# Score and maxima matmuls of a sparse attention, issued by column groups of 32

## The edit

Each maxima matmul and each score matmul of up to 128 stationary columns is written as up to four matmuls of at most 32 stationary columns, each writing its own quarter of the partitions of the same bank, with the same moving operand. The semaphore is raised by the last of them. `weigh` is not touched.

```diff
                             for hd in range(HEADS):
-                                full(pe.matmul(bank()[0:s.P, 0:size],
-                                               queries(n)[0:3 * DH, hd, qt * s.P:(qt + 1) * s.P],
-                                               K[s.index][0:3 * DH, b, hd, k0:k0 + size], start=True, stop=True))
+                                w = bank()
+                                for a in range(0, s.P, 32):
+                                    e = min(a + 32, s.P)
+                                    mm = pe.matmul(w[a:e, 0:size],
+                                                   queries(n)[0:3 * DH, hd, qt * s.P + a:qt * s.P + e],
+                                                   K[s.index][0:3 * DH, b, hd, k0:k0 + size], start=True, stop=True)
+                                full(mm)
                                 yield
...
                     for j in range(2):
                         hd = 2 * pair + j
-                        mm = pe.matmul(ps[0:rows, 2 * slot + j, 0:s.QC],
-                                       K[s.index][0:3 * DH + 2, b, hd, kt * 128:kt * 128 + rows],
-                                       queries(n)[0:3 * DH + 2, hd, :], start=True, stop=True)
+                        for a in range(0, rows, 32):
+                            mm = pe.matmul(ps[a:a + 32, 2 * slot + j, 0:s.QC],
+                                           K[s.index][0:3 * DH + 2, b, hd, kt * 128 + a:kt * 128 + a + 32],
+                                           queries(n)[0:3 * DH + 2, hd, :], start=True, stop=True)
                     mm.then_inc(scores_ready, 1)
```

## The program it belongs to

```python
Q = (f @ qw + qb).reshape(B, N, NUM_HEADS, d).transpose(0, 2, 1, 3)
...
scores = jnp.einsum('bhnd,bhmd->bhnm', Q, K) / jnp.sqrt(jnp.float32(d))
_, idx = jax.lax.top_k(scores.mean(axis=2), k)
sV = jnp.take_along_axis(V, idx[..., None], axis=2)
ss = jnp.take_along_axis(scores, idx[:, :, None, :], axis=3)
aw = jax.nn.softmax(ss, axis=-1)
o = jnp.einsum('bhnk,bhkd->bhnd', aw, sV)
```

## Baseline

| what | value |
|---|---|
| median time (3 runs, 2777.02 to 2878.88) | 2779.39 us |
| profiled execution: its span | 2776.8 us |
| TensorE matmul busy | 2468.5 us (89%) |
| TensorE weight load busy | 1048.7 us (38%) |
| VectorE busy | 1796.6 us (65%) |
| ScalarE busy | 1237.5 us (45%) |
| `attend`, 440 to 640 us: matmul / VectorE / ScalarE busy of 200 us | 193.75 / 149.83 / 120.81 us |
| `attend`, 440 to 640 us: granted clock of TensorE | 1.00 of full speed |
| max reductions on VectorE (L1469), each | 606 ns, x1488 |

### One profiled run, no edit

One profiled execution on the slowest core, in us unless ns is written; L12 is line 12 of the kernel. 1 busy time (PEld: TensorE's weight loads), 2 busy tenths in 40 slices (PEclk: granted clock), 3 DMA queues, 4 the chain that ended last, 5 costly groups with the idle time before them and its releaser, 6 DMA issues. The chain is left out here.

```text
span 2776.8 us, 44515 instructions; the slowest of 8 cores (2767.1 to 2776.8 us)
## 1 busy us (share of the span) xinstructions
PE 2468.5 (89%) x17455; PEld 1048.7 (38%) x17455; DVE 1796.6 (65%) x3754; ACT 1237.5 (45%) x1726; POOL 314.6 (11%) x335
## 2 busy tenths in 40 slices
PE   2998799999999887999999997889999997679799
PEld 0654223322236442322222444323322224334598
DVE  7367777777724686777776156877777742664764
ACT  0244356656643442656566335436656660202122
POOL 1241100000003310000000033100000000014100
PEclk9556799999985587999999756989999998779999
DMA  2000000000000000000000000000000002100132
GB/s 74 1 1 1 16 13 14 8 10 10 6 1 1 1 10 11 13 10 12 10 9 3 1 1 1 13 11 14 10 9 10 10 1 64 43 1 1 43 99 62
DMA packets 51122, 43.48 MB, mean 16 GB/s; under 512 B 19703, under 2 KB 45562, under 8 KB 50362
## 3 DMA queue, kind: packets, MB, share of 16 engines
q1 hardware_dynamic: 48898, 39.01, 5.3%
q10 hardware_dynamic: 2016, 1.64, 0.2%
HBM read 26.06 MB, written 0.29 MB: 9 GB/s over the span
## 5 line engine op out<-in xcount | busy, mean ns | idle before, releaser
L672 ACT ACTIVATE step_room<-ps,factors 128x768 f32<-128x768 f32 (+2 forms) x876 | 770.8, 882 | 629.2 <-PE ps L961 625.3
L1469 DVE TENSOR_REDUCE max_parts<-ps 128x1 f32<-128x512 f32 (+3 forms) x1488 | 850.8, 606 | 294.0 <-PE ps L922 285.3
L978 PE MATMUL ps<-step_room,V 128*32 128x384 f32 (+4 forms) x3504 | 722.4, 491 | 12.7 <-ACT step_room L672 7.4
L982 PE MATMUL ps<-step_room,ones 128*32 128x384 f32 (+4 forms) x3504 | 722.4, 491 | 0.0
L922 PE MATMUL ps<-K,kv_big 96*128 96x512 f16 (+3 forms) x1488 | 543.1, 372 | 46.6 <-DVE max_parts L1469 20.2
L961 PE MATMUL ps<-kv_big,K 98*128 98x384 f16 (+2 forms) x1752 | 425.5, 324 | 11.3 <-DMA kv_big<-shift 11.3
L922 PEld LDWEIGHTS ps<-K,kv_big 96*128 96x128 f16 (+2 forms) x1488 | 145.7, 100 | 570.5 <-DVE max_parts L1469 455.0
L978 PEld LDWEIGHTS ps<-step_room,V 128*32 128x32 f32 (+3 forms) x3504 | 127.0, 108 | 285.1 <-issue 205.3
L961 PEld LDWEIGHTS ps<-kv_big,K 98*128 98x128 f16 (+2 forms) x1752 | 164.5, 103 | 183.5 <-issue 99.8
L1458 DVE TENSOR_SCALAR step_room<-places,place 72x128 f16<-72x128 f16 (+12 forms) x624 | 201.7, 379 | 25.5 <-PE ps L901 23.2
L576 POOL TENSOR_TENSOR O<-O,sums 128x384 f32<-128x384 f32 (+2 forms) x54 | 48.4, 896 | 1465.2 <-DVE sums L1500 1465.2
(11 more groups left out here) (283 smaller groups left out, 2559.4 us busy)
## 6 DMA issues: line engine op xcount, KB each, us to landing
kv_big<-q_high SPq DMA_DIRECT2D x288, 24.0 KB, 1.8
filt<-in_phi SPq DMA_DIRECT2D x64, 108.0 KB, 2.6
m_in<-in_m_plus SPq DMA_DIRECT2D x16, 256.0 KB, 3.0
m_in<-in_m_minus SPq DMA_DIRECT2D x16, 256.0 KB, 3.4
kv_big<-q_low SPq DMA_DIRECT2D x144, 24.0 KB, 1.8
x<-in_x SPq DMA_DIRECT2D x2, 1152.0 KB, 10.8
up_w<-in_up SPq DMA_DIRECT2D x1, 2304.0 KB
kv_big<-q_high SPq DMA_DIRECT2D x96, 18.0 KB, 1.8
```

The lines of the kernel that those rows point to most:

```text
L672: act.activation(probs[0:rows, slot, :, 0:s.QC], ps[0:rows, 2 * slot:2 * slot + 2, 0:s.QC], ACT.Exp, scale=factors[0:rows, 2:3]).then_inc( ...
L978: pe.matmul(ps[DH * j:DH * (j + 1), 4 + pair, 0:s.QC], V[s.index][0:rows, b, kt, hd * DH:(hd + 1) * DH], probs[0:rows, slot, j, 0:s.QC], s ...
L982: mm = pe.matmul(ps[64 + DH * j:64 + DH * (j + 1), 4 + pair, 0:s.QC], ones[0:rows, 0:DH], probs[0:rows, slot, j, 0:s.QC], start=kt == 0, s ...
L1469: free(dve.tensor_reduce(max_parts[0:s.P, place_, hd * s.QT + qt, k:k + 1], bank()[0:s.P, 0:size], AX, ALU.max))
```

## Measured

New time over old: 0.947, so faster.

The kernel got faster: its time is 0.947 of that of before (95% interval 0.943 to 0.951).

What follows compares the result with a forecast made beforehand. The prediction took TensorE to bound the kernel where the change acts. From 2779 us it took 166 us of gaps and added 49 us of issue, giving 2662 us; it forecast 2660 us, range 2605 to 2745.

Steps and rivals of the forecast that it cites:

- TensorE bounds attention: In the tabled stretch of attention, TensorE is busy 193.75 of 200 us at full clock, and the exponential waits for the scores.
- gaps stand at the borders of weigh: Between maxima and weigh 0.09 us, between weigh's second pass and the next maxima 0.10 us; both should go.
- The size of the gaps: At weigh's two borders, 0.19 us in each of 876 attention steps, 166 us saved in all.
- The charge for issuing four times as many matmuls: On TensorE, 0.015 us for each group of four, 3.7 groups a step, 49 us added in all.
- The strongest way to the other side: Split groups run partly one after the other, 0.1 us per group: 324 us added, 2937 us; slower by over 2%: 0.13.
- Nearly all on the path: Nearly all of the summed change in attention, from 2779 to 2662 us, was to reach the kernel's time.
- VectorE rising to about 85% busy: In the tabled stretch of attention, VectorE rises from 75% and gives back a few us in waits for maxima banks.

## Looking back

### Why the prediction was right, and which terms were off

The main cause, shown: TensorE paid about 0.115 us each time that the width of the stationary weights changed between 32, 64 and full from one matmul to the next, and the change gave nearly all matmuls of attention weights of at most 32 columns. In the same step of attention (one block of keys for one pair of heads and one chunk of queries), with two maxima matmuls of 512 columns beside it, four changes of width gave 1.87 us (only the scores split), two gave 1.65 us (the kernel before) and none gave 1.41 us (the whole change). The kernel before paid it twice in nearly every one of 876 steps, entering and leaving the four 32-column matmuls that weigh V. Full width is not only 128 columns: before, a maxima matmul started 0.16 us after the last score matmul of 128 columns, whether it had 72, 96 or 128 columns (medians).

Point by point:

- That TensorE bounds attention, and that gaps stand at the borders of weigh because the new weights aren't loaded under the stream that still runs: right. Before, weigh's weight loads began with its matmuls; after, 0.22 us ahead of them. The Trainium skill states the rule in "TensorEngine Tiling (Array Packing)", Key Properties: "Changing tiling mode (not just tile) drains the TensorE". By that rule the gap should follow every passage between full width, 64 and 32 columns, and the runs agree: with the maxima alone in 32 columns the gaps moved to both sides of the scores and the profiled span was 2755.6 us against 2776.8; with 64 columns beside weigh's 32 (maxima of the small grids in 32) they stayed, at 2789.5 us.
- The size of the gaps, put at 0.19 us a step, 166 us in all: too small. The step fell from 1.64 to 1.41 us, by 0.23 us. The prediction took each of the two passes of weigh as a stream of 0.34 us; after the change a pass took 0.32 us, so that 2 x 0.02 us of the gaps had been counted as stream. At 0.23 us the term would be 876 x 0.23 = 201 us.
- The charge for issuing four times as many matmuls, 0.015 us for each group of four, 49 us in all: there was none. A group of four started its successor after 0.22 us (512 columns) as the single matmul had, and two groups of scores after 0.33 us as two matmuls had. The strongest way to the other side, groups that run partly one after the other, did not happen for the same reason.
- "Nearly all on the path": not quite. 201 us were removed and the attention of the three layers got 147 us shorter. About 25 us went to the exponential on ScalarE, which the prediction left out of the path after the change: in steps without maxima it became what weigh waits for, and these steps fell only from 1.21 us to 1.00 and 1.18 us in turn. With half of the exponential left out they fell to 0.97 us and the kernel from 2630.3 to 2604.8 us. The 33 steps in which a transpose stands beside the scores kept their changes of width, 1.38 us before and 1.37 after (medians), and the 33 with a full-width output projection gained only 0.10 us on average, where 0.23 us had been counted for each. What is left of the 54 us wasn't told apart.
- VectorE rising to about 85% busy and giving back a few us: it rose from 72% to 81% over the same stretch of a layer's attention. TensorE's waits for it at the maxima went from 20.2 to 23.0 us, and those for the exponential at weigh from 7.4 to 16.7 us.

So the mechanism was right, and that the forecast of 2660 us came as near to 2630 us as it did was partly luck: the charge of 49 us that wasn't there and the 35 us of gaps not seen made it too slow by 84 us, and the 54 us that didn't reach the end made it too fast.

### What to carry to other kernels

Where matmuls with stationary weights of different column width (32, 64, full) alternate on TensorE, look in the timeline at whether the weight load of one starts under the stream of the last or only at its end; if it waits, count the changes of width and make the widths equal. Convert every matmul of the alternation or none: the scores alone made this kernel 3.9% slower, and pieces of unequal width inside one product (64 and 32) cost changes of their own and run one after the other. When TensorE's step gets shorter, follow next the chain through the other engines and back: here exponential, weigh, scores and the wait for the next exponential took 2.17 us for two steps, more than the 2 x 0.98 us that TensorE needs for them, though the exponential alone (0.88 us on average) is shorter than a step.

### What the runs showed of the hardware that was not expected

- Four f16 matmuls of 32 columns with the same moving data ran as fast as one of 128: 0.22 us for 512 moving columns and 0.33 us for two tiles of 384, with no cost for the fourfold number of loads and matmuls that the timeline could show.
- A change between 64 and 32 columns costs as much as one between full width and 32: the attention step with two maxima of 512 columns lasted 1.66 and 1.65 us.
- A maximum split into pieces of 64 and 32 columns took 0.52 us up to the next matmul, where the same maximum whole took 0.19 us.
- Transposes behaved like matmuls of full width, though their weights have 12 columns: the scores followed one after 0.113 us when they had 128 columns and after 0.205 us when they had 32 (medians).
